# Key rows interleaved over the partitions, and five pieces of work moved in the steps of a cross-attention

## What was changed

Key rows: `wk` and `bk` are reordered so that the 32 rows of a pair of heads lie on every fourth partition of `KT`. The stack has its three parts on partitions 0, 1 and 2 modulo 4 and zeros on 3, and the score matmul contracts 128 rows instead of 96. The zeros are written once by DVE and POOL; ACT spreads `wq` fourfold into `wq_wide`, and a query projection is one matmul of 128 columns per k instead of three of 32. `fold_heads` makes four outputs of 32 rows, each in a column group of its own, and stands right behind `weigh`. The sums are inverted in the sixth step instead of the second; two of ACT's context copies and all projections of the next batch row come a step later.

```diff
-C_AT = {(0, 6): 0, (1, 0): 1, (1, 1): 2, (1, 2): 3}
+C_AT = {(0, 6): 0, (1, 0): 1, (1, 2): 2, (1, 3): 3}
...
-PROJECT_FROM = TB + 3
+PROJECT_FROM = TB + 4
...
-SUMS_AT, FOLD_AT, CT_AT = 1, 3, 5
+SUMS_AT, FOLD_AT, CT_AT = 5, 3, 5
...
         def stack_keys(u, i):
 
             b, a = u // NQ, u % NQ
+            if u == 0:
+                sp.wait_ge(stack_zeroed, 2)
             sp.wait_ge(p_kept, projected(b, ("k", a // 2, NCOL - 1)))
             if u >= 2:
                 sp.wait_ge(s_read, PIECES * (u - 2) + NCOL * (i + 1) + TWO)
-            rows = slice((2 * (a % 2) + i) * PR, (2 * (a % 2) + i + 1) * PR)
             for n, part in enumerate((KT[0], KT[0], KT[1])):
-                sp.dma_start(stack[n * PR:(n + 1) * PR, u % 2, i, :].bitcast(F32),
-                             part[rows, :].bitcast(F32)).then_inc(stacked[u % 2][i], 16)
+                sp.dma_start(stack[n::QH, u % 2, i, :].bitcast(F32),
+                             part[2 * (a % 2) + i::QH, :].bitcast(F32)).then_inc(stacked[u % 2][i], 16)
...
+        nc.gpsimd.memset(stack[:, 1, :, :].bitcast(F32), 0.0).then_inc(stack_zeroed, 1)
...
             for k in range(KC):
-                for n in range(STACK_PARTS):
-                    last = nc.tensor.matmul(queries_to(p)[n * PR:(n + 1) * PR, :], wq[:, k, p * PR:(p + 1) * PR], xnT[:, k, :],
-                                            start=(k == 0), stop=(k == KC - 1))
+                last = nc.tensor.matmul(queries_to(p), wq_wide[:, k, p * P:(p + 1) * P], xnT[:, k, :],
+                                        start=(k == 0), stop=(k == KC - 1))
...
-            nc.tensor.matmul(score_bank[m % 2][:, 0:n], QS[u % 2][0:SR, i, :, :], stack[0:SR, u % 2, i, at:at + n],
+            nc.tensor.matmul(score_bank[m % 2][:, 0:n], QS[u % 2][:, i, :, :], stack[:, u % 2, i, at:at + n],
                              start=True, stop=True).then_inc(s_filled, 1)
...
         def fold_heads(b, a):
 
             pe.wait_ge(out_read, unit(b, a) + 1)
-            for h in range(QH):
-                last = nc.tensor.matmul(out_bank[a % 2][(h % 2) * LQ:(h % 2 + 1) * LQ, D + (h // 2) * HD:D + (h // 2 + 1) * HD],
-                                        raw_out[a % 2][:, h % 2, :], fold[:, h, :], start=True, stop=True)
+            for i in range(2):
+                for g in range(P // PR):
+                    h, half = 2 * i + g * PR // LQ, slice(g * PR % LQ, g * PR % LQ + PR)
+                    last = nc.tensor.matmul(out_bank[a % 2][g * PR:(g + 1) * PR, D + i * HD:D + (i + 1) * HD],
+                                            raw_out[a % 2][:, h % 2, half], fold[:, h, :], start=True, stop=True)
             last.then_inc(folded, 1)
...
         def beside(b, a, f):
             u = unit(b, a)
-            if f == FOLD_AT and u:
-                fold_heads((u - 1) // NQ, (u - 1) % NQ)
...
             weigh(*first)
             weigh(*second)
+            for b, a, f in (first, second):
+                if f == FOLD_AT and unit(b, a):
+                    fold_heads((unit(b, a) - 1) // NQ, (unit(b, a) - 1) % NQ)
             turn_ahead(*second)
...
+        act.wait_ge(wq_loaded, 16)
+        for k in range(KC):
+            nc.scalar.copy(wq_wide[:, k, :].rearrange("d (m n) -> d m n", n=QH),
+                           wq[:, k, :].rearrange("d (m n) -> d m n", n=1).to_broadcast([P, D, QH])).then_inc(wq_spread, 1)
...
+        nc.vector.memset(stack[:, 0, :, :].bitcast(F32), 0.0).then_inc(stack_zeroed, 1)
         dve.wait_ge(x_loaded, 16)
...
-        "wk": a["L0_xattn_wk"].reshape(D, D),
+        "wk": by_row(a["L0_xattn_wk"].reshape(D, D)).reshape(D, D),
```

More of the change, by code:

```diff
@@ L30 @@
 PR = 2 * HD
-SR = 3 * PR
 NU = B * NQ
@@ L163, in cross_attention @@
     V = [sb(late, f"V{r}", [P, ST, D]) for r in range(2)]
+    probs_at = late.at
     probs = [sb(late, f"probs{r}", [P, 2, S]) for r in range(2)]
@@ L170, in cross_attention @@
     by_query = sb(late, "by_query", [P, NPAIR, HD])
-    fold, pairmask = sb(late, "fold", [P, QH, HD]), sb(late, "pairmask", [P, 2, LQ])
+    fold, pairmask = sb(late, "fold", [P, QH, HD]), sb(late, "pairmask", [P, 2, 2, LQ])
     bk, bv, bq = sb(late, "bk", [P, KC]), sb(late, "bv", [P, 2]), sb(late, "bq", [P, NPAIR])
@@ L177, in cross_attention @@
     stats, mv, std = sb(late, "q_stats", [P, NT, 6]), sb(late, "q_mv", [P, NT, 2]), sb(late, "q_std", [P, NT])
-    wq = sb(keep.starting, "wq", [P, KC, D])
+    wq, wq_wide = sb(keep.starting, "wq", [P, KC, D]), sb(Region(probs_at, keep.late.end), "wq_wide", [P, KC, QH * D])
     xn, xnT = sb(keep.starting, "q_xn", [P, NT, D]), sb(keep.starting, "q_xnT", [P, KC, TOK])
@@ L191, in cross_attention @@
     p_filled, k_high, p_kept = sem("c_projected"), sem("k_high"), sem("c_projection_kept")
+    stack_zeroed, wq_spread = sem("stack_zeroed"), sem("wq_spread")
     stacked = [[sem(f"stacked{r}_{i}") for i in range(2)] for r in range(2)]
@@ L310, in stack_queries @@
             r, u = a % 2, unit(b, a)
-            low = slice(PR, 2 * PR)
-            q = lambda rows, i: queries[rows, 2 * a + i:2 * a + i + 1, b * LQ:(b + 1) * LQ].to_broadcast([rows.stop - rows.start, 2, LQ])
+            q = lambda i: queries[:, 2 * a + i:2 * a + i + 1, b * LQ:(b + 1) * LQ].to_broadcast([P, 2, LQ])
             if u >= 2:
@@ L322, in stack_queries @@
             for i in range(2):
-                nc.gpsimd.tensor_tensor(QS[r][0:SR, i, :, :], q(slice(0, SR), i), pairmask[0:SR, :, :], ALU.mult).then_inc(qs_high, 1)
+                nc.gpsimd.tensor_tensor(QS[r][:, i, :, :], q(i), pairmask[:, 1, :, :], ALU.mult).then_inc(qs_high, 1)
             pool.wait_ge(qs_high, 2 * u + 2)
             for i in range(2):
-                nc.gpsimd.tensor_tensor(raw_q[low, i, :, :], q(low, i), pairmask[low, :, :], ALU.mult).then_inc(raw_ready, 1)
+                nc.gpsimd.tensor_tensor(raw_q[:, i, :, :], q(i), pairmask[:, 0, :, :], ALU.mult).then_inc(raw_ready, 1)
             pool.wait_ge(raw_ready, 2 * u + 2)
             for i in range(2):
-                nc.gpsimd.tensor_tensor(QS[r][low, i, :, :], raw_q[low, i, :, :], QS[r][low, i, :, :].bitcast(F32),
+                nc.gpsimd.tensor_tensor(QS[r][:, i, :, :], raw_q[:, i, :, :], QS[r][:, i, :, :].bitcast(F32),
                                         ALU.subtract).then_inc(qs_ready, 1)
@@ L333, in gpsimd @@
         pool.wait_ge(half_ready, 1)
+        nc.gpsimd.memset(stack[:, 1, :, :].bitcast(F32), 0.0).then_inc(stack_zeroed, 1)
+        pool.wait_ge(stack_zeroed, 1)
         layer_norm_root(pool, nc, std, keep.minus_half, chain, std_ready)
@@ L494, in tensor @@
         last.then_inc(xT_filled, 1)
-        pe.wait_ge(wq_loaded, 16)
+        pe.wait_ge(wq_spread, KC)
         pe.wait_ge(xT_kept, 1)
@@ L557, in keep_queries @@
             act.wait_ge(q_filled, 2 * (p // 2) + 2)
-            nc.scalar.activation(queries[0:SR, p, :], queries_to(p)[0:SR, :], ACT.Identity,
-                                 bias=bq[0:SR, p:p + 1], scale=float(HD) ** -0.5).then_inc(q_kept, 1)
+            nc.scalar.activation(queries[:, p, :], queries_to(p), ACT.Identity,
+                                 bias=bq[:, p:p + 1], scale=float(HD) ** -0.5).then_inc(q_kept, 1)
         def exponentials(b, a, i, half):
@@ L600, in scalar @@
         act.dma_start(bq[:, :], dram["bq"]).then_inc(q_loaded, 16)
-        act.dma_start(pairmask[:, :, :], dram["pairmask"]).then_inc(mask_loaded, 16)
+        act.dma_start(pairmask[:, :, :, :], dram["pairmask"]).then_inc(mask_loaded, 16)
+        act.wait_ge(wq_loaded, 16)
+        for k in range(KC):
+            nc.scalar.copy(wq_wide[:, k, :].rearrange("d (m n) -> d m n", n=QH),
+                           wq[:, k, :].rearrange("d (m n) -> d m n", n=1).to_broadcast([P, D, QH])).then_inc(wq_spread, 1)
         act.wait_ge(xT_filled, 1)
@@ L1658, in laid_out @@
     repeated = lambda v: np.broadcast_to(v.reshape(1, -1), (P, v.size))
-    rows = np.arange(P) % PR // HD
+    rows, part = np.arange(P) // QH // HD, np.arange(P) % QH
+    by_row = lambda v: v.reshape(*v.shape[:-1], KC, QH, PR).swapaxes(-1, -2)
     query = np.arange(P) % LQ
@@ L1666, in laid_out @@
         "wq": a["L0_xattn_wq"].reshape(D, D),
-        "wk": a["L0_xattn_wk"].reshape(D, D),
+        "wk": by_row(a["L0_xattn_wk"].reshape(D, D)).reshape(D, D),
         "wv": a["L0_xattn_wv"].reshape(D, D),
-        "bq": np.tile(a["L0_xattn_bq"].reshape(NPAIR, PR).T, (P // PR, 1)),
-        "bk": a["L0_xattn_bk"].reshape(KC, P).T,
+        "bq": np.repeat(a["L0_xattn_bq"].reshape(NPAIR, PR).T, QH, axis=0),
+        "bk": by_row(a["L0_xattn_bk"].reshape(D)).reshape(KC, P).T,
         "bv": a["L0_xattn_bv"].reshape(NPAIR, 2, HD).transpose(0, 2, 1).reshape(P, 2),
@@ L1688, in laid_out @@
         "ident": np.eye(P, dtype=f),
-        "pairmask": np.repeat((rows[:, None] == np.arange(2)[None, :]).astype(f), LQ, axis=1).reshape(P, 2, LQ),
+        "pairmask": np.repeat(np.stack([(rows[:, None] == np.arange(2)[None, :]) & (part < n)[:, None] & (part >= m)[:, None]
```

(1 more changed line is left out.)

## What the kernel has to compute

```python
def _L0_xattn_ref(inputs_q, inputs_kv, bias, wq, bq, wk, bk, wv, bv, wo, bo):
    q = jnp.einsum('bld,dhk->blhk', inputs_q, wq) + bq
    k = jnp.einsum('bld,dhk->blhk', inputs_kv, wk) + bk
    v = jnp.einsum('bld,dhk->blhk', inputs_kv, wv) + bv
    q = q / jnp.sqrt(HEAD_DIM)
    logits = jnp.einsum('bqhd,bkhd->bhqk', q, k) + bias
    attn = jax.nn.softmax(logits, axis=-1)
    ctx = jnp.einsum('bhqk,bkhd->bqhd', attn, v)
    return jnp.einsum('bqhd,hdf->bqf', ctx, wo) + bo
...
x = x + _L0_xattn_ref(_layernorm(x), ctx_1024, bias, ...)
x = x + _L0_attn_ref(_layernorm(x), ...)
x = x + _L0_ffn_ref(_layernorm(x), ...)
```

## The kernel as it stood

| | |
|---|---|
| median of 3 runs | 406.19 us (405.64 to 408.46) |
| profiled execution, its own time | 407.98 us |
| its span, slowest core (core 7) | 406.2 us; cores 398.0 to 406.2 us |
| mean granted TensorE clock | 0.969 to 0.985 of full speed |
| PE busy | 372.5 us (92%) |
| PE weight loads, VectorE (DVE), ACT, GpSimd (POOL) busy | 321.0, 265.3, 225.9, 75.9 us |
| chain that ended last | PE 66%, DMA 13%, SyncE's queue (SPq) 12%, DVE 3%, ACT 2% |

### Profiler output for the unedited kernel

How to read it: one execution, slowest core, us unless ns; L and a number is a source line. 1 busy time by engine, 2 the same in 40 slices (tenths; PEclk the granted TensorE clock), 3 DMA queues, 4 the chain that set the end, 5 groups by cost and what they waited for, 6 DMA issues and landing times.

```text
span 406.2 us, 8794 instructions; the slowest of 8 cores (398.0 to 406.2 us)
## 1 busy us (share of the span) xinstructions
PE 372.5 (92%) x3352; PEld 321.0 (79%) x3352; DVE 265.3 (65%) x694; ACT 225.9 (56%) x558; POOL 75.9 (19%) x128
## 2 busy tenths in 40 slices
PE   1998866999988999969999989999999999999997
PEld 0687645888667886758876877789889999999997
DVE  3637852657857578646678485656635959878971
ACT  1614754435867347744376647564644686567550
POOL 0342245022281213722024010000000000000000
PEclk9999988899999999989999999999999889899999
DMA  7979996290881906907439806420503776653000
GB/s 169 322 173 265 237 232 196 52 219 3 192 215 26 210 11 135 265 9 160 84 71 247 249 11 200 139 75 0 187 24 111 262 246 210 210 203 108 3 0 28
DMA packets 25818, 58.47 MB, mean 144 GB/s; under 512 B 4144, under 2 KB 16560, under 8 KB 25648
## 3 DMA queue, kind: packets, MB, share of 16 engines
q1 hardware_dynamic: 25072, 57.57, 51.9%
q10 hardware_dynamic: 704, 0.33, 0.3%
HBM read 37.95 MB, written 0.26 MB: 94 GB/s over the span
## 4 chain that ended last, share of the span: by engine, by line
PE 66%; DMA 13%; SPq 12%; issue 3%; DVE 3%; ACT 2%; POOL 0%; ACTq 0%; DVEq 0%
PE bank L361 14%; PE bank L1440 10%; PE bank L1401 10%; DMA stack<-KT_low 10%; SPq L264 8%; PE bank L413 7%; PE bank L898 4%; PE bank L433 4%; PE bank L963 4%; SPq L254 3%; PE bank L399 2%; DMA raw_wv<-in_wv 2%; PE bank L1423 2%; PE bank L1383 2%; PE bank L925 2%
## 5 line engine op out<-in xcount | busy, mean ns | idle before, releaser
L657 DVE CUSTOM_DVE_ANT_0 probs<-bank,bias 128x400 f32<-128x400 f32 (+2 forms) x128 | 70.9, 570 | 35.5 <-PE bank L399 35.0
L413 PE MATMUL bank<-ident,probs 128*128 128x128 f32 (+1 forms) x416 | 68.1, 286 | 9.9 <-ACT probs L567 9.9
L567 ACT ACTIVATE probs<-probs,neg_max 128x802 f32<-128x802 f32 x64 | 61.6, 964 | 22.7 <-DVE neg_max L662 22.7
L413 PEld LDWEIGHTS bank<-ident,probs 128*128 128x128 f32 (+1 forms) x416 | 48.0, 143 | 24.6 <-ACT probs L567 12.1
L399 PE MATMUL bank<-stack,QS 96*128 96x400 f32 (+1 forms) x128 | 46.0, 394 | 5.2 <-DVE top L657 4.4
L535 ACT COPY PT<-bank 128x512 f32<-128x512 f32 x64 | 33.7, 527 | 26.5 <-PE bank L413 25.8
L433 PE MATMUL bank<-PT,V 128*32 128x128 f32 (+1 forms) x832 | 37.6, 283 | 4.1 <-ACT PT L535 3.8
L535 DVE COPY PT<-bank 128x512 f32<-128x512 f32 x48 | 32.9, 686 | 7.5 <-PE bank L413 7.1
L553 ACT ACTIVATE KT_high<-bank,bk 128x400 fp32r<-128x400 f32 (+1 forms) x32 | 18.8, 595 | 32.6 <-PE bank L361 21.1
L323 POOL TENSOR_TENSOR QS<-queries,pairmask 96x128 fp32r<-96x128 f32 x32 | 14.2, 463 | 120.3 <-PE bank L399 119.6
L1481 ACT ACTIVATE h_raw<-bank,b 128x256 f32<-128x256 f32 x56 | 24.3, 503 | 22.1 <-PE bank L1401 16.2
(11 more groups left out here) (147 smaller groups left out, 871.1 us busy)
## 6 DMA issues: line engine op xcount, KB each, us to landing
raw_w<-in_w SPq DMA_DIRECT2D x16, 1024.0 KB, 6.6
stack<-KT_high SPq DMA_DIRECT2D x64, 200.2 KB, 4.2
stack<-KT_low SPq DMA_DIRECT2D x32, 200.2 KB, 4.3
bias<-in_bias SPq DMA_DIRECT2D x8, 800.5 KB, 12.3
raw_c<-in_ctxT SPq DMA_DIRECT2D x8, 401.0 KB, 5.6
raw_c<-in_ctxT SPq DMA_DIRECT2D x8, 400.0 KB, 8.6
a_wo<-in_a_wo SPq DMA_DIRECT2D x1, 2048.0 KB, 8.9
a_wq<-in_a_wq SPq DMA_DIRECT2D x1, 1536.0 KB, 9.5
```

Source lines behind the costliest of these rows:

```text
L413: last = nc.tensor.transpose(turn_bank[r][0:n, (t % 2) * D + i * P:(t % 2) * D + (i + 1) * P], probs[a % 2][:, i, t * P:t * P + n], ident[ ...
L567: nc.scalar.activation(probs[r][:, i, at:to], probs[r][:, i, at:to], ACT.Exp, bias=neg_max[r][:, i:i + 1], accum_out=total[r][:, i, half:h ...
L657: nc.vector.tensor_tensor_reduce(probs[r][:, i, at:at + n], score_bank[m % 2][:, 0:n], bias[:, 2 * a + i, at:at + n], 1.0, LOWEST, ALU.add ...
```

## On the chip

New time over old: 0.9525, so faster.

The changed kernel takes 388.26 us (386.94 to 389.08), against 407.32 us for the kernel before in the same runs: a ratio of 0.9525, 95% interval 0.9462 to 0.9588.

A forecast was written before the change was run, and what follows sets the result against it. The prediction took PE to bound most cross-attention stretches, running dry once per batch row. From 406.2 us it took 6 (waits), 2 (clock) and 3 (folds), added 1 (start): about 396, set at 397 for the slowest core, range 390 to 404.5.

The forecast's parts named there:

- The mechanism: Cross-attention, once per batch row: ACT waits for the last old-key stack, delaying exponentials and transposes; PE lost 9.9 us.
- what the waits cost: At cross-attention batch changes: 6 of the 9.9 us PE lost waiting for exponentials were expected back.
- the later projections: At batch changes: projecting a step later moves ACT's wait by one step, about 1.9 us, half of 3.7.
- the faster copies: Stack copies at batch changes: spread over every fourth partition they should land sooner, deciding the other half of ACT's wait.
- the clock: Stretches behind two gaps, clock 0.82 and 0.91: full clock would save up to 4.5 us; shorter gaps give 2 us.
- The folds: Cross-attention folds on PE, 0.43 us per unit: four column groups at once should halve that, saving 3 us.
- The cost at the start: Kernel start, where transfers are waited for: zeros, spread query weights and wider query matmuls, 1 us against.

## Looking back

### Why the prediction was right in direction and too small

The main cause of the measured 19 us is the interleaving of the key rows, through the landing of the copies that stack the keys. With it alone, folds, sums, projections and context copies at their old steps, the kernel took 385.5 us, 0.944 (0.941 to 0.948) of before: 22 us less, more than the whole change. With everything but it, 405.3 us, 0.995. For 14 of the 22 us the copies alone are shown to be the cause: with the same matmuls, and only the reading of the copies put back to neighbouring partitions, a copy landed in a median of 4.4 us instead of 2.4 and the kernel took 399.9 us. The other 8 us go with a shorter longest copy (7.0 us instead of 12.7), but the wider score and query matmuls came with them and were not tried by themselves. Little of the 8 us looks theirs: a score matmul of 400 columns took 384 ns on average against 389 before (slowest cores, 50 to 215 us), and the first exponentials came 0.8 us sooner on the mean of the cores.

- **The mechanism held.** The prediction named the wait of ScalarE (ACT) for the last stack copy, with exponentials and transposes behind it on TensorE (PE). From 50 to 215 us on the slowest core, PE waited 9.9 us for exponentials and ACT 11.1 us for stack copies before; with the rows alone 1.0 and 0.4 us.
- **The step that failed: what the waits cost, and how it was shared out.** The prediction gave half of ACT's wait to the later projections and half to the faster copies, and counted 6 us for PE's wait and 2 us for the clock. The interleaved rows alone brought 22 us; the copies' median from issue to landing fell from 4.2 to 2.4 us. With only the steps moved, ACT's wait for stacks fell from 9.6 to 7.3 us on the mean of the cores, not by half, and its wait for contexts grew from 2.8 to 7.7 us. Why so little is open in part. Stack copies of the second and third batch row wait themselves for keys from the moved projections, and moved along; those of the first row do not, and the wait at the first change of batch row fell least, from 3.5 to 3.2 us (from 3.0 to 2.0 and from 3.2 to 2.1 us at the other two).
- **The later projections were counted as a gain of some 3 us; with the later context copies they cost about 6.** With the two put back in the changed kernel it took 382.3 us instead of 388.3. The context load stands in SyncE's queue behind the stack copies that moved; on the slowest core ACT waited 3.5 us for it, and the clock in the stretch from 100 to 120 us was 0.83. Part of that core's loss lies ahead of the moved steps and is not explained.
- **A wait was put at nothing.** ACT also waited for contexts, 6.0 us on the slowest core before and 2.8 us on the mean of the cores. With the rows alone this fell to nothing and 0.6 us.
- **The clock was sized at 2 us, with 4.5 us read from two stretches as the most.** The granted clock, averaged over the cores, was 0.979 before and 1.000 with the rows alone. If PE were the bound throughout, 0.021 x 402 = 8.4 us would hang on it; that is an upper estimate. Stretch by stretch, some 5 us of it lie between 40 and 260 us, where the waits are. The rest lies in the experts, and the waits are not shown to be its cause: on the slowest core before, the clock was 0.87 and 0.86 in two stretches in which PE was busy all the time, and the kernel with only the steps moved, which keeps most of the waits for stacks, was at the full clock there. The two stretches of before (span, PE, weight loads, DVE, ACT, POOL, then granted clock):

```profile
320.00:340.00 20.00, 20.00 (x129) 18.84 (x128) 15.11 (x18) 15.83 (x35) 0.00 (x0) 0.87 0.55 172
340.00:360.00 20.00, 20.00 (x158) 20.00 (x158) 18.40 (x21) 14.17 (x34) 0.00 (x0) 0.86 0.58 201
```

- **The folds came out near their number, in part by luck.** The four small matmuls that fold the sums were to take half of 0.43 us per unit, 3 us in all. They took 0.31 us instead of 0.43, which is 1.9 us for 16 units. Folds moved and sums inverted late, together, bring 3.3 us by the medians; what each of the two brings was not tried apart.
- **The cost at the start was taken too high.** 1 us was counted against the change for zeros and wider query matmuls; with the rows alone the first exponentials came at 33.5 to 34.9 us on the eight cores, against 34.5 to 35.8 before.

The slowest core of before and that of the rows alone lie 22.5 us apart in their profiles. Of these, 15.1 us fall in the three units with a change of batch row, where ACT waited for stacks: some 9 us of idle PE, and some 6 us at a lower clock. That includes the lower clock behind an earlier wait for contexts. 2.9 us fall in the two units ahead of the first change, where ACT waited 3.8 us for contexts, and 2.5 us behind the last exponentials of the cross-attention; the remaining 2 us are spread. That the copies gained by leaving room for the bias in the first batch row was tried, with half of the bias bytes left out of the kernel before: 406.1 us, 0.997 (0.993 to 1.001), so that is not the cause.

### What to carry to other kernels

Count a stall on the bounding engine together with the lower clock that may follow it: here the unit with a wait of 3.24 us took 2.8 us longer at the full clock, and the one with a wait of 3.97 us took 5.0 us longer at a mean clock of 0.90. When work is moved a step later to give slack to a wait, follow the queue that feeds the wait: if its transfers start from the same work, they move along, and whatever stands behind them in the queue is late too. For a copy inside the on-chip memory, lay out both sides; one side alone can be worse than none.

### What the runs showed of the hardware

A copy of 32 rows of 6.4 KB within the on-chip memory (SBUF) landed in a median of 4.2 us between neighbouring partitions, 2.4 us with every fourth partition on both sides, 4.4 us with only the writing spread, and 8.5 us with only the reading spread, on the slowest cores of four kernels that make the same transfers; with the writing spread, the score matmuls contract 128 rows instead of 96. That the last is twice as slow as no spreading was not expected, and why it is stays open.

The Trainium skill, "SBUF — State Buffer", section "Door 1: The DMA port swizzle", says that DMA bandwidth depends on how many of the 16 ports the partitions reach, and that partitions 0 to 31 reach 8; by its formula every fourth partition reaches all 16. The Trainium skill gives this for transfers between the off-chip memory (HBM) and SBUF. The traces here agree with it where both sides are spread (2.4 us against 4.2). If it held for each side of a copy inside SBUF, spreading only the reading would do no harm; the measured 8.5 us contradict that, and the measurement decides.
